# Two expert stages: biases by gathered rows or by products, gates applied per slot, results added up in memory by the stores

**Profiler page.** How to read it: one execution, slowest core, us unless ns; L and a number is a source line. 1 busy time by engine, 2 the same in 40 slices (tenths; PEclk the granted TensorE clock), 3 DMA queues, 4 the chain that set the end, 5 groups by cost and what they waited for, 6 DMA issues and landing times.

```text
span 1301.7 us, 20236 instructions
## 1 busy us (share of the span) xinstructions
PE 1101.3 (85%) x6536; PEld 952.8 (73%) x6568; DVE 792.3 (61%) x1746; ACT 557.3 (43%) x911; POOL 336.0 (26%) x286
## 2 busy tenths in 40 slices
PE   6669997399999964897599998499989995888998
PEld 4548997288888853897377776389978994778886
DVE  8876565666666638674666664744554676554443
ACT  1134333276777633772355563343333343443110
POOL 2141331122332212540133332013302233061011
PEclk9869998599999985897699999699999997889999
DMA  8503833611111122605211111422114212041010
GB/s 292 185 3 117 306 105 104 224 33 32 32 38 34 32 78 88 255 22 184 74 49 44 44 46 54 154 68 78 43 65 160 83 35 101 1 122 32 25 33 29
DMA packets 58330, 114.14 MB, mean 88 GB/s; under 512 B 8919, under 2 KB 40069, under 8 KB 57493
## 3 DMA queue, kind: packets, MB, share of 16 engines
q1 hardware_dynamic: 47764, 90.58, 20.3%
q0 software_dynamic: 7648, 19.77, 4.8%
q10 hardware_dynamic: 2848, 2.88, 0.6%
HBM read 91.26 MB, written 21.95 MB: 87 GB/s over the span
## 4 chain that ended last, share of the span: by engine, by line
PE 61%; issue 16%; DVE 9%; DMA 5%; POOL 4%; ACT 2%; SPq 1%; POOLq 0%; another core or an unknown queue 0%; DVEq 0%; ACTq 0%
PE psum L571 14%; PE psum L573 13%; PE psum L572 13%; PE psum L1577 7%; PE psum L750 3%; PE psum L1560 3%; POOL probs L1068 3%; PE psum L1175 2%; DMA x_rows<-normed 2%; PE psum L1553 1%; DVE normed L595 1%; PE psum L1540 1%; POOL sorted_rows L2410 1%; DVE stats L578 1%; PE psum L622 1%
## 5 line engine op out<-in xcount | busy, mean ns | idle before, releaser
L1797 DVE TENSOR_TENSOR w_up_lo<-expert_w,w_up_hi 128x1024 fp32r<-128x1024 f32 x116 | 142.0, 1225 | 82.0 <-ACT w_up_hi L1627 78.2
L968 DVE TENSOR_TENSOR pt_lo<-psum,pt_hi 128x512 fp32r<-128x512 f32 x132 | 81.1, 641 | 138.3 <-ACT pt_hi L861 138.3
L1068 POOL TENSOR_TENSOR probs<-probs,adj_rows 128x1354 f32<-128x1354 f32 x33 | 96.0, 2908 | 250.7 <-ACT probs L831 250.7
L571 PE MATMUL psum<-values_hi,pt_hi 128*128 128x256 f32 x484 | 142.7, 295 | 12.7 <-DVE pt_lo L968 12.6
L861 ACT CAST pt_hi<-psum 128x512 fp32r<-128x512 f32 x132 | 68.7, 551 | 183.3 <-PE psum L750 175.4
L1627 ACT CAST w_up_hi<-expert_w 128x1024 fp32r x116 | 121.3, 1048 | 42.0 <-DVE target_row L1787 26.7
L573 PE MATMUL psum<-values_hi,pt_lo 128*128 128x256 f32 x484 | 137.8, 285 | 0.0
L572 PE MATMUL psum<-values_lo,pt_hi 128*128 128x256 f32 x484 | 137.4, 284 | 0.0
L1886 POOL DMA_INDIRECT y_rows<-slot_y,target_row x58 | 57.3, 988 | 270.7 <-DVE slot_y L1824 270.7
L1577 PE MATMUL psum<-expert_w,ht_rest 128*128 x464 | 110.4, 381 | 0.8 <-ACT ht_rest L1656 0.8
L571 PE MATMUL psum<-w_up_hi,xt_hi 128*128 128x512 f32 x232 | 108.9, 469 | 1.5 <-issue 1.1
(11 more groups left out here) (409 smaller groups left out, 2834.6 us busy)
## 6 DMA issues: line engine op xcount, KB each, us to landing
adj_rows<-in_adj SPq DMA_DIRECT2D x30, 677.0 KB, 4.6
expert_w<-in_L_ffn_W SPq DMA_DIRECT2D x16, 1024.0 KB, 10.5
expert_w<-in_L_ffn_Wgu SPq DMA_DIRECT2D x8, 1024.0 KB, 8.4
adj_t_rows<-in_adj_t SPq DMA_DIRECT2D x10, 677.0 KB, 8.0
gathered<-y_rows SPq DMA_DIRECT2D x8, 512.0 KB, 5.7
expert_w<-in_L_ffn_Wd SPq DMA_DIRECT2D x8, 512.0 KB, 10.2
routed_raw<-in_f_routed_out SPq DMA_DIRECT2D x4, 1024.0 KB, 9.1
mask_dram<-mask_bias SPq DMA_DIRECT2D x10, 338.5 KB, 6.3
```

Source lines behind the costliest of these rows:

```text
L571: eng.matmul(o, lhs[0], rhs[0], start=start, stop=False)
L968: v.tensor_tensor(pt_lo[:, n_ % NPT, 0:w_ * P], psum[:, turn_bank(x, n_), 0:w_ * P], pt_hi[:, n_ % NPT, 0:w_ * P].bitcast(F32), ALU.subtra ...
L1068: ins = p.tensor_tensor(probs[:, r % NPROB, 0:N], probs[:, r % NPROB, 0:N], adj_rows[:, r % NADJ, :], ALU.mult)
L1797: v.tensor_tensor(up_lo_of[x][parity][:, :, cols], up_w[:, e, :, cols].rearrange("p o k n -> p (o k) n"), up_hi_of[x][parity][:, :, cols]. ...
```

**Timings so far.**

| what | value |
|---|---|
| time, median of 3 (lowest, highest) | 1307.09 us (1302.32, 1308.5) |
| profiled execution: its time; its span | 1303.41 us; 1301.7 us |
| busy: PE, PEld, DVE, ACT, POOL | 85%, 73%, 61%, 43%, 26% |
| chain that ended last | PE 61%, issue 16%, DVE 9%, DMA 5%, POOL 4%, ACT 2% |
| L1_ffn: last products of two slots in a row | start 399.40 and 406.99 us |
| L2_ffn: the same | start 763.22 and 768.95 us |
| a slot's store, issue to landing (min/median/max) | 2.4/2.4/5.2 us |
| `slot_vals` on DVE, two instructions | 1.56 us |
| L2_ffn: first read of the results, last scaling on DVE | start 814.85 and 829.55 us |

**Computes.**

```python
for e in range(E):                                   # L1_ffn: hidden 1024
    h = jax.nn.relu(t @ W1[e] + b1[e])
    y = h @ W2[e] + b2[e]
    out = out + combine[:, e:e + 1] * y              # two gates per row, the rest 0
...
gu = jnp.einsum('nd,edh->enh', xf, Wgu) + bgu[:, None, :]     # L2_ffn: hidden 512
g, u = jnp.split(gu, 2, axis=-1)
h = jax.nn.silu(g) * u
eo = jnp.einsum('enh,ehd->end', h, Wd) + bd[:, None, :]
out = jnp.einsum('end,ne->nd', eo, comb)
...
x = x + L1_ffn(layernorm(x))                         # likewise L2_ffn
```

**Change tried.** In L1_ffn the bias products go. GpSimd gathers the slot's expert's bias rows, the same row for all 128 partitions; VectorE adds the hidden bias to PSUM into `slot_h` and ScalarE applies the relu there; ScalarE scales the output bias by the gate. In L2_ffn the bias products stay, and their three parts are made at the stage's start instead of in the first stage. In both, the gates are split in three parts and brought into slot order by further one-hot products; VectorE scales a slot's results as it takes them out of PSUM. The residual is stored to memory during the graph layer ahead, the slots' stores add to it there, each waiting for the one before, and the sum alone is read back.

```diff
+        acc_rows = nc.dram_tensor("acc_rows", [NP + P, D], F32).ap()
...
         def load_results(q, x):
...
-                for which in range(2):
...
-                    q.dma_start(gathered[:, t0:t0 + whole, which, :], y_rows[base_ + t0 * P:base_ + (t0 + whole) * P, :]
...
+                q.dma_start(resid[:, t0:t0 + whole, :],
+                            acc_rows[t0 * P:(t0 + whole) * P, :].rearrange("(t p) n -> p t n", p=P)).then_inc(y_loaded[c], 16)
...
+        def store_resid(q, x):
+            for r in range(TILES):
+                q.wait_ge(gs.mixed_taken, gb[x]["mixed_taken"] + r + 1)
+                q.dma_start(acc_rows[r * P:(r + 1) * P, :], resid[:, r, :]).then_inc(ms.acc_stored, 16)
...  # TensorE
+            for i in range(2 * TILES):
+                ins = pe.matmul(psum[:, 7, 0:3 * SLOTS], place_hot[:, i, :],
+                                gate_vals[:, i, :, :].rearrange("p c k -> p (c k)"), start=i == 0, stop=i == 2 * TILES - 1)
...
-                    pe.matmul(psum[:, c, :], one(sel_rows[:, e, :]), bias_rows24[:, cols], start=False, stop=True).then_inc(
-                        s.h_ready, 1)
+                    if x == "L2_ffn":
+                        ins = pe.matmul(psum[:, c, :], one(sel_rows[:, e, :]), bias_parts[:, cols], start=False, stop=True)
...  # ScalarE
+            def scale_bias(k, parity, half):
...
+                a.activation(bias_down[parity][:], bias_down[parity][:], ACT.Copy,
+                             scale=slot_gate[:, k:k + 1] if isinstance(k, int) else slot_gate[:, bass.ds(k, 1)]).then_inc(
...
-                    ins = a.activation(gathered[0:r_, t, 1, :], gathered[0:r_, t, 1, :], ACT.Copy,
-                                       scale=gate[0:r_, t, 1:2])
...  # VectorE
+            for c in range(3):
+                ins = v.tensor_tensor(gate_vals[:, :, c, :], slot_hot[:], each(gate_parts[:, c], SLOTS), ALU.mult)
...
+            def biased(k, c, parity, half):
...
+                v.tensor_tensor(slot_h[:, cols], psum[:, c, :], bias_up[:, parity, cols], ALU.add).then_inc(s.h_biased, 1)
...
-                v.tensor_copy(slot_y[:, parity, :], psum[:, 5, 0:D]).then_inc(s.y_kept, 1)
+                if x == "L1_ffn":
+                    ins = v.scalar_tensor_tensor(slot_y[:, parity, :], psum[:, 5, 0:D], by, bias_down[parity][:],
+                                                 ALU.mult, ALU.add)
+                else:
+                    ins = v.tensor_scalar(slot_y[:, parity, :], psum[:, 5, 0:D], by, None, ALU.mult)
...
-                    ins = v.scalar_tensor_tensor(resid[0:r_, t, :], gathered[0:r_, t, 0, :], gate[0:r_, t, 0:1],
-                                                 resid[0:r_, t, :], ALU.mult, ALU.add)
...  # GpSimd
-                p.indirect_dma_start(y_rows, bass.IndirectOffsetOnAxis(target_row[:, k:k + 1], 0),
-                                     slot_y[:, parity, :], None).then_inc(s.y_stored[parity], 16)
+                if k == 0:
+                    p.wait_ge(s.acc_stored, 16 + begun["acc_stored"] + 16 * TILES)
+                else:
+                    p.wait_ge(s.y_stored[1 - parity], begun["by_parity"][1 - parity] + 16 * ((k - 1) // 2 + 1))
+                p.indirect_dma_start(acc_rows, bass.IndirectOffsetOnAxis(target_row[:, k:k + 1], 0),
+                                     slot_y[:, parity, :], None, compute_op=ALU.add).then_inc(s.y_stored[parity], 16)
+            def gather_expert(to, rows, k, loaded):
+                p.indirect_dma_start(to, None, rows, bass.IndirectOffsetOnAxis(slot_expert[:, k:k + 1].bitcast(U32), 0)).then_inc(
+                    loaded, 16)
...
             for k in range(SLOTS):
...
+                if x == "L1_ffn" and k + 2 < SLOTS:
+                    p.wait_ge(s.h_biased, 2 * k + 2)
+                    load_up_bias(k + 2)
                 p.wait_ge(s.y_kept, begun["y_kept"] + k + 1)
                 store(k, k % 2)
+                if x == "L1_ffn" and k + 2 < SLOTS:
+                    load_down_bias(k + 2)
```

More of the change, by code:

```diff
@@ L116, in build @@
         expert_pick = keep("expert_pick", [P, E])
-        gate = keep("gate", [P, TILES, 2])
+        gate = keep("gate", [P, 2, TILES])
+        slot_gate = keep("slot_gate", [P, SLOTS])
+        spare_lane = keep("spare_lane", [P, 1])
         rank_down = keep("rank_down", [P, TILES, E])
@@ L241, in build @@
         expert_w = m("expert_w", [P, E * 4096])
-        sel_rows = m("sel_rows", [P, E, P], BF16)
-        bias_rows24 = m("bias_rows24", [P, 1024 + D], BF16)
+        m9 = Area(m.at)
+        sel_rows = m9("sel_rows", [P, E, P], BF16)
+        bias_parts = m9("bias_parts", [P, 1024 + D], BF16)
+        bias_up = m("bias_up", [P, 2, 1024])
+        bias_down1 = m("bias_down1", [P, D])
         router_raw = m("router_raw", [P, KD, E])
@@ L257, in build @@
         w_up_lo2 = m7("w_up_lo2", [P, KD, 1024], F32R)
+        bias_rest = m7("bias_rest", [P, 1024 + D])
+        assert m9.at <= m.at and m7.at <= shared_at + 4 * E * 4096
         up_hi_of = {"L1_ffn": (w_up_hi, w_up_hi), "L2_ffn": (w_up_hi, w_up_hi2)}
@@ L266, in build @@
         slot_hot = m5("slot_hot", [P, 2 * TILES, SLOTS], BF16)
+        gate_vals = Area(m5.at)("gate_vals", [P, 2 * TILES, 3, SLOTS], BF16)
+        assert m5.at + 4 * 3 * TILES * SLOTS <= shared_at
         slot_vals = m5("slot_vals", [P, 2 * TILES, 2, SLOTS], BF16)
+        gate_parts = Area(router_at)("gate_parts", [P, 3, 2, TILES], BF16)
+        gate_rest = Area(router_at + 4 * TILES * E)("gate_rest", [P, 2, TILES])
         m6 = Area(normed_at)
@@ L450, in build @@
             r_loaded = sem("moe_r_loaded")
-            b_spread = sem("moe_b_spread")
+            x_loaded = [sem(f"moe_x_loaded{i}") for i in range(2)]
+            y_stored = [sem(f"moe_y_stored{i}") for i in range(2)]
+            up_bias_loaded = [sem(f"moe_up_bias_loaded{i}") for i in range(2)]
+            down_bias_loaded = [sem(f"moe_down_bias_loaded{i}") for i in range(2)]
+            bias_step = sem("moe_bias_step")
+            bias_loaded = sem("moe_bias_loaded")
             item_ready = sem("moe_item_ready")
@@ L465, in build @@
             down_loaded = sem("moe_down_loaded")
-            sel_ready = sem("moe_sel_ready")
+            h_biased = sem("moe_h_biased")
             w_hi = sem("moe_w_hi")
@@ L481, in build @@
             y_kept = sem("moe_y_kept")
-            y_scaled = sem("moe_y_scaled")
+            down_bias_scaled = sem("moe_down_bias_scaled")
+            gate_step = sem("moe_gate_step")
+            acc_stored = sem("moe_acc_stored")
         for x in moe_layers:
[L484 to L487, removed]
+            ml[x] = ms
         if moe_layers:
             y_loaded = [sem(f"y_loaded{i}") for i in range(NG)]
-            b_loaded = sem("b_loaded")
-            b_split = sem("b_split")
-            b_placed = sem("b_placed")
         class zs:
@@ L1399, in build @@
                 for x, kh in (("L1_ffn", 8), ("L2_ffn", 4))}
-        y_loads = [32, 32, 64]
+        y_loads = [16, 16, 32]
         TURNS = list(range(0, TILES, 2))
+        PARTS = (0, 64, 96)
+        BIAS_STEPS = {"room": 1, "split": 2}
         H_CHUNKS_OF = {"L1_ffn": 2, "L2_ffn": 1}
         SPLIT_DOWN = {"L1_ffn": True, "L2_ffn": False}
-        moe_counts = dict(w_loaded=16 * E, down_loaded=16 * E, b_spread=16 * 6, sel_ready=2, item_ready=len(TURNS) + 1, item_hi=len(TURNS),
-                          logits=1, gap=1, gap_exp=1, chosen=1, counted=1, placed=1, rows_stored=16, hot_ready=2, mapped=1,
+        GATE_STEPS = {name: i + 1 for i, name in enumerate(("made", "split", "in_slots"))}
+        moe_counts = dict(w_loaded=16 * E, down_loaded=16 * E, item_ready=len(TURNS) + 1, item_hi=len(TURNS),
+                          logits=1, gap=1, gap_exp=1, chosen=1, counted=1, placed=1, rows_stored=16, hot_ready=3, mapped=2,
                           sources_ready=1, x_turned=SLOTS, w_hi=2 * SLOTS, w_lo=2 * SLOTS, xt_hi=SLOTS,
                           xt_lo=SLOTS, h_ready=2 * SLOTS, silu_kept=0, h_kept=2 * SLOTS, h_turned=2 * SLOTS, ht_hi=SLOTS,
-                          ht_lo=SLOTS, ht_kept=SLOTS, down_hi=SLOTS, down_lo=SLOTS, y_ready=SLOTS, y_kept=SLOTS, y_scaled=NG)
+                          ht_lo=SLOTS, ht_kept=SLOTS, down_hi=SLOTS, down_lo=SLOTS, y_ready=SLOTS, y_kept=SLOTS, gate_step=len(GATE_STEPS), acc_stored=16 * TILES)
         for i, x in enumerate(moe_layers):
             mb[x] = {name: i * n_ for name, n_ in moe_counts.items()}
-            mb[x].update(r_loaded=32 * i)
+            mb[x].update(r_loaded=32 * i, by_parity=[16 * i * ((SLOTS + 1) // 2), 16 * i * (SLOTS // 2)])
         def load_router(q, x):
@@ L1422, in load_biases @@
         def load_biases(q):
[L1423 to L1443, removed]
+            q.wait_ge(ms.bias_step, BIAS_STEPS["room"])
+            for part in PARTS:
+                q.dma_start(bias_rest[part:part + E, 0:1024], d["L2_ffn_bgu"]).then_inc(ms.bias_loaded, 16)
```

(171 more changed lines are left out.)

28 lines of the change are left out of this document (10 added, 18 removed).

**Effect.** Change in run time: -0.44%.

The changed kernel takes 1301.3 us (median of 14 runs, 1297.95 to 1305.42) beside 1307.07 us before: ratio 0.9956, 95% interval 0.9943 to 0.997. It is faster by 0.4%, not by the 2% that was forecast. The two profiled executions are closer to one another than the medians: 1302.67 us with a span of 1301.0 us after, 1303.41 us and 1301.7 us before.

A forecast was written before the change was run, and what follows sets the result against it. The prediction took TensorE to set the first expert stage's time, with VectorE and GpSimd having room. Its sum was 1307 - 15 - 17 + 6 = 1281 us, range 1268 to 1298.

The forecast's parts named there:

- The second stage's slots keep their bias products and their 5.8 us.: Second expert stage's slot loop: bias products stay, each slot still takes 5.8 us, so no change was counted there.
- The slower rival: Both expert loops: accumulating stores need 8 us to land, 8 us a slot, +62 and +11 us, about 1366 us; slower 0.09.
- First stage, "about -15 us": First expert stage's slots: dropped bias products save 0.57 us of each slot's TensorE time, about -15 us over 28 slots.
- The ends, -8 and -9 us: Read-back after each expert stage: half the bytes and no scaling, about -8 us after the first, -9 us after the second.
- about 6 us for the gate products and the later landing: Added costs: gate products before the first slot, and accumulating stores landing later at each end, together about +6 us.
- The gate products, forecast to show 2.4 us in the second stage: Three VectorE products before the first slot, about 2.4 us: exposed in the second stage, mostly covered in the first.

**Why the prediction was wrong.**

The forecast was 1281 us (1268 to 1298), from 1307; measured were 1301.3 us. The main cause of the difference: in the second expert stage the adding store occupies GpSimd 1.59 us instead of 0.99 us, and the gather of a later slot's rows stands behind it in GpSimd's order. Begun 0.60 us later, the gather of every other slot falls just behind a subtraction on VectorE and then takes 1.98 us instead of 0.97 us. It had about 1.0 us to spare and lost 1.6 us, so TensorE waited for rows, and the stage's slots took 183.5 us from first to last result instead of 160.8. With the gather issued ahead of the store, and all else left, the kernel took 1275.9 us, 0.9786 of the kernel before instead of 0.9956, and that stretch 158.9 us.

- **The step that failed: "The second stage's slots keep their bias products and their 5.8 us."** The products were kept, but the slots went to about 6.5 us, 22.7 us over the stage. The step looked at what the change does to the engine that sets the pace, and at GpSimd only as idle time: 99.4 us ahead of 20 stores in the first stage. Idle time says how much more work an engine can hold, not when the next instruction in its order is wanted. The second stage's gather had about 1.0 us of room, readable in the trace before (issued at 715.25, 2.8 us to land, wanted at 719.07).
- **The slower rival named the wrong part of the store.** It had both loops paced by an adding store that must land before the next, at 8 us each. A store landed in about 3.8 us, and the next was issued 5.3 us or more behind it. With the gather moved ahead of the store, and adding and wait both kept, the stretch took 158.9 us: the wait costs nothing in the loop. With plain stores, which take GpSimd 0.99 us, it took 161.4 us and the kernel 0.9823 of the time before. What grew was the time on GpSimd.
- **Delay alone is enough.** The kernel before, with the gather made 0.72 us later by other GpSimd work between store and gather in that stage, took 1325.04 us beside 1306.06 us, with no adding anywhere. So the adding transfers are not needed for the loss. The 0.72 us are less than the room of 1.0 us; here too the loss comes with gathers that begin behind the subtraction and take 2.01 us.
- **First stage, "about -15 us": right, a little large.** Its slots took 199.9 us from first to last result instead of 213.0, so -13.1 us; most go at 7.04 us instead of 7.59 us, and three times the chain of waits goes through a row gather that stands behind the longer store and a bias gather in GpSimd's order, for 0.4 to 1.0 us each.
- **The ends, -8 and -9 us less about 6 us for the gate products and the later landing: a little too careful.** The two stretches from the last result to the next norm shrank by 7.5 and 7.8 us with the stores' landing in them. The gate products, forecast to show 2.4 us in the second stage, hardly did: its start, from the row store at 609.92 (591.53 after) to the first result, went from 39.2 to 38.9 us. VectorE's three (2.28 us) and TensorE's 22 small ones behind them (1.79 us) ran mostly while the first slot's rows were being gathered: from `source_row` to the first turn of rows it took 4.33 us (611.65 to 615.98) instead of 3.95 us (630.47 to 634.42).
- **Two stretches that the forecast did not count, +3.8 and +3.1 us: the cause stays open.** The first result of the first stage came at 268.5 us in the changed kernel and in the same with plain stores in the second stage, but at 265.1 us with the gather moved in the second stage, against 264.7 us before; the code up to there is the same in these three. TensorE's granted clock from 216 to 224 us was 0.64 in the two late ones, nearer to its lower level of 1.2 GHz (0.50), 0.79 in the third and 0.77 before, and the rows were stored at 227.45, 227.49, 224.55 and 223.75 us. So this delay does not come with every execution of the changed code. All that follows the second stage took 470.0, 468.3 and 470.1 us in the same three, 466.9 us before, and 466.8 us in the kernel before with the gather made later: this loss of 1.4 to 3.3 us goes with the change, though in code that it does not touch; why was not tried.

With the failed term put right the forecast's sum would have been near: 1307 - 15 - 17 + 6 + 22.7 = 1303.7 us, beside 1301.3 us measured.

**What to carry to other kernels.**

When an instruction on an engine with idle time gets longer, look at what stands behind it in that engine's order, and at the room between when that lands and when it is wanted; the idle share tells nothing of either. Issue the transfer that the pace-setting engine waits for ahead of anything that waits for results: here moving one gather in front of one store was worth about 1.7% of the kernel (0.9786 of the time before instead of 0.9956), while the instructions stayed as long as they were. And price a store that adds by its issuing engine as well as by its landing.

**What the runs showed of the hardware.**

A store of 128 rows of 1 KB that adds to memory takes GpSimd 1.59 us to issue in the second stage (1.62 us in the first) where a plain one takes 0.99 us, and lands about 3.8 us after its issue (median of the kernel with the gather moved) instead of 2.4 us (median of the kernel before).

A gather issued on GpSimd just after VectorE has begun a subtraction with both operands in SBUF takes about 1 us longer. In the changed kernel with the gather ahead of the store, the gather at 686.72, 0.11 us behind the subtraction, took 1.97 us; the one at 692.41, 0.01 us ahead of it, took 0.99 us. In the kernel before with the late gather it is the same: 2.01 us at 690.37, 0.07 us behind the subtraction at 690.30. Both long gathers end about 0.85 us after the subtraction's end (688.69 against 687.83, 692.38 against 691.53), as if most of their work had only begun there. The same holds deeper inside a subtraction, where there is less to wait for: in the first stage of the kernel before, the gather at 395.68, 0.70 us behind a like subtraction that began at 394.98 and took 1.23 us, took 1.37 us and ended 0.84 us after it. Behind a subtraction with one operand in PSUM nothing was lost: in the changed kernel the gather at 664.77, 0.28 us behind `xt_lo`'s subtraction, took 0.99 us. So a shift of a tenth of a microsecond decides over one whole microsecond, which is why a store 0.60 us longer cost more than 0.60 us.

The Trainium skill, page "SBUF — State Buffer", section "SBUF: two separate sides", states that a VectorE operation with two inputs in SBUF and a GpSimd operation that reads SBUF contend for a shared pair of ports, which is an exclusive lock: whichever starts first has it for the whole instruction and the other "fully blocks". For GpSimd behind VectorE the traces agree, for a gather whose row numbers lie in SBUF (1.97 and 2.01 us against 0.99 us). For VectorE behind GpSimd they do not show it: the subtraction at 692.42, with the gather begun 0.01 us earlier, took 1.24 us against 1.22 us.
